# Output projection of attention moved from its own stage to the final combine, per tile of 128 tokens

### What is the reference?

```python
def reference(x, Wq, bq, Wk, bk, Wv, bv, Wo, gate_up_proj, down_proj, router_w):
    xn = _layernorm(x, axis=-1)                 # x: (4, 4096, 2048) f32
    s = attn(xn, Wq, bq, Wk, bk, Wv, bv, Wo)
    g = silu(ffn(xn, gate_up_proj, down_proj, router_w))
    return x + s * g

def attn(hidden_states, ...):                   # 32 query heads, 8 kv heads, head dim 64
    ...
    sim = einsum('bghnd,bhsd->bghns', q, k) + alibi_bias
    out = einsum('bghns,bhsd->bghnd', softmax(sim), v)
    out = out.transpose(0, 3, 2, 1, 4).reshape(b, n, Q_HEADS * d)
    return out @ Wo.T                           # the output projection, 2048 x 2048

def ffn(x, gate_up_proj, down_proj, router_w):  # 8 experts, hidden 1408, top 2
    ...
    def step(acc, per_expert):
        gup, dp, cw = per_expert
        gate, up = split(h @ gup.T, 2, axis=-1)
        y = silu(gate) * up @ dp.T
        return (acc + cw[:, None] * y, None)
    ...
```

### What was edited?

The stage of the projection and `SPS` are gone. Each attention slot is stored to `SPAOT` in DRAM once it is finished (64 stores of 128 KB). The four column blocks of `Wo` are loaded to `wo0` (behind the first block's down weights) and `wo1` (three blocks, behind the last gate/up matmul, in the place of `gupw`). In the combine TensorE computes one tile of 128 tokens at a time, all 2048 columns into four banks of PSUM, in two sets; VectorE multiplies out of PSUM. `aot` holds two of four chunks of 512 tokens. The gathers into `y1` and `y2` now wait for `sOut` and not for `sCm`, since the weighted sum and SiLU work in place in `y1`, and `gbuf` has one buffer. The first two pieces of gate/up weights are loaded during attention, the other two and the first tokens after it.

```diff
@@ -102,7 +102,7 @@
     XN = nc.dram_tensor("XN", [OWN, D], BF16, kind="Internal").ap()
     TOK = nc.dram_tensor("TOK", [NSUB * 128, 1], I32, kind="Internal").ap()
     YD = nc.dram_tensor("YD", [NSUB * 128, D], F32, kind="Internal").ap()
-    SPS = nc.dram_tensor("SPS", [16, 128, D], BF16, kind="Internal").ap()
+    SPAOT = nc.dram_tensor("SPAOT", [4, 128, 16, 512], BF16, kind="Internal").ap()
 
     es = contextlib.ExitStack()
...
@@ -263,27 +262,29 @@
 
         es5 = contextlib.ExitStack()
         sbuf5 = alloc(es5)
-        gupw = sbuf5("gupw", [128, 11, 4096], BF16)
+        dwnw = sbuf5("dwnw", [128, 4, 11, 512], BF16)
         xg = sbuf5("xg", [128, 2, D], BF16)
-        es4 = contextlib.ExitStack()
-        sbuf4 = alloc(es4)
-        sm = sbuf4("sm", [128, 8, 512], BF16)
-        woT = sbuf4("woT", [128, 2, 16, 512], BF16)
-        es4.close()
         xTb = sbuf5("xTb", [128, 16, 256], BF16)
-        dwnw = sbuf5("dwnw", [128, 4, 11, 512], BF16)
         he = sbuf5("he", [128, 11, 256], BF16)
         silu_t = sbuf5("silu_t", [128, 2, 256], BF16)
         yb = sbuf5("yb", [128, 4, 2, 512], F32)
+        es4 = contextlib.ExitStack()
+        sbuf4 = alloc(es4)
+        gupw = sbuf4("gupw", [128, 11, 4096], BF16)
+        wo0 = sbuf4("wo0", [128, 16, 512], BF16)
+        es4.close()
+
+        wo1 = sbuf5("wo1", [128, 3, 16, 512], BF16)
+        aot = sbuf5("aot", [128, 2, 16, 512], BF16)
         es5.close()
         es6 = contextlib.ExitStack()
         sbuf6 = alloc(es6)
         y1 = sbuf6("y1", [128, 2, D], F32)
         y2 = sbuf6("y2", [128, 2, D], F32)
-        gbuf = sbuf6("gbuf", [128, 2, D], F32)
-        sob = sbuf6("sob", [128, 2, D], BF16)
+        gbuf = sbuf6("gbuf", [128, D], F32)
         outb = sbuf6("outb", [128, 2, D], F32)
         es6.close()
+        woT = lambda n: wo0 if n == 0 else wo1[:, n - 1, :, :]
 
         bank = lambda i: pp[i // 2][:, i % 2, :]
         bankh = lambda i: bank(i).bitcast(BF16)
...
@@ -329,29 +330,36 @@
             e.wait_ge(sSc2, 512)
             e.dma_start(out=toki[:], in_=TOK.rearrange("(j p) o -> p (j o)", p=128),
                         allow_slow_non_contiguous=True).then_inc(sTi, 16)
-            for i in range(64):
-                n, m = i // 16, i % 16
-                e.wait_ge(sOe, i + 1)
-                e.dma_start(out=SPS[m, :, n * 512:(n + 1) * 512], in_=sm[:, i % 8, :]).then_inc(sSm[i % 8], 16)
-            for j in range(8):
-                e.wait_ge(sSm[j], 128)
+            for t in range(NSLOT):
+                o, c = t // 4, t % 4
+                e.wait_ge(sAo, t + 1)
+                e.dma_start(out=SPAOT[c, :, o, :], in_=aoT[:, o, c * 512:(c + 1) * 512]).then_inc(sAoSt[c], 16)
             barrier(e, 1)
             sp_moe(e)
             for i in range(16):
                 if i >= 2:
                     e.wait_ge(sOS[i % 2], 16 * (i // 2))
                 e.dma_start(out=outb[:, i % 2, :], in_=X[i * 128:(i + 1) * 128, :]).then_inc(sXL[i % 2], 16)
-                if i >= 2:
-                    e.wait_ge(sOut, i - 1)
-                e.dma_start(out=sob[:, i % 2, :], in_=SPS[i]).then_inc(sSB[i % 2], 16)
                 if i >= 1:
                     sp_out(e, i - 1)
+                if i % 4 == 0 and 4 <= i <= 8:
+                    e.wait_ge(sO, i)
+                    sp_aot(e, i // 4 + 1)
             sp_out(e, 15)
             e.wait_ge(sOS[0], 128)
             e.wait_ge(sOS[1], 128)
 
+        def sp_aot(e, c):
+            e.dma_start(out=aot[:, c % 2, :, :], in_=SPAOT[c]).then_inc(sAot[c % 2], 16)
+
         def sp_moe(e):
             for b in range(NBLK):
+                if b == NBLK - 1:
+                    for c in range(4):
+                        e.wait_ge(sAoSt[c], 256)
+                    e.wait_ge(sGU, 11 * NBLK)
+                    sp_aot(e, 0)
+                    sp_aot(e, 1)
                 for n in range(4):
                     for j in range(2):
                         e.wait_ge(sYe, b * 8 + n * 2 + j + 1)
@@ -398,26 +406,29 @@
                     e.wait_ge(sMv, 64 * (g - 1))
                     e.dma_start(out=tab[:, g % 2, :, :], in_=TAB[g]).then_inc(sTab[g % 2], 16)
             e.wait_ge(sQ, NSLOT)
-            for n in range(2):
-                e.dma_start(out=woT[:, n, :, :], in_=WO[n]).then_inc(sWO[n], 16)
             last_gup = e.to_reg(NE * 3 * 128 - 1)
             last_gul = e.to_reg(NE * 128 - 1)
             last_dwn = e.to_reg(NE * 4 * 128 - 1)
             e.wait_ge(sTi, 16)
             e.wait_ge(sIdx, 1)
+            pool_gate(e, 0, 0, last_gup, last_gul)
+            pool_gate(e, 0, 1, last_gup, last_gul)
             e.wait_ge(sAo, NSLOT)
+            barrier(e, 1)
             pool_tokens(e, 0)
-            pool_gates(e, 0, last_gup, last_gul)
-            for n in range(2, 4):
-                e.wait_ge(sO, 16 * (n - 1))
-                e.dma_start(out=woT[:, n % 2, :, :], in_=WO[n]).then_inc(sWO[n % 2], 16)
-            barrier(e, 1)
+            for c in range(4):
+                e.wait_ge(sAoSt[c], 256)
+            pool_gate(e, 0, 2, last_gup, last_gul)
+            pool_gate(e, 0, 3, last_gup, last_gul)
             pool_moe(e, last_gup, last_gul, last_dwn)
+            e.wait_ge(sGU, 11 * NBLK)
+            for n in range(1, 4):
+                e.dma_start(out=woT(n)[:], in_=WO[n]).then_inc(sWO[n], 16)
             for i in range(8):
                 e.wait_ge(sYs[i], 16 * NBLK)
             for i in range(16):
                 if i >= 2:
-                    e.wait_ge(sCm, i - 1)
+                    e.wait_ge(sOut, i - 1)
                 e.indirect_dma_start(out=y1[:, i % 2, :], out_offset=None, in_=YD,
                                      in_offset=bass.IndirectOffsetOnAxis(ap=slot_i[:, 0, i:i + 1], axis=0)
                                      ).then_inc(sY1[i % 2], 16)
...
@@ -431,20 +442,20 @@
                                      in_offset=bass.IndirectOffsetOnAxis(ap=toki[:, 2 * b + j:2 * b + j + 1], axis=0)
                                      ).then_inc(sXg, 16)
 
-        def pool_gates(e, b, last_gup, last_gul):
-            for p in range(4):
-                if b:
-                    e.wait_ge(sGU, (b - 1) * 11 + min(3 * p + 3, 11))
-                e.indirect_dma_start(
-                    out=gupw[:, 3 * p:min(3 * p + 3, 11), :].rearrange("p a x -> p (a x)"), out_offset=None,
-                    in_=GUP if p < 3 else GUL,
-                    in_offset=bass.IndirectOffsetOnAxis(ap=ig[:, b, p:p + 1], axis=0),
-                    bounds_check=last_gup if p < 3 else last_gul, oob_is_err=False).then_inc(sGW[p], 16)
+        def pool_gate(e, b, p, last_gup, last_gul):
+            if b:
+                e.wait_ge(sGU, (b - 1) * 11 + min(3 * p + 3, 11))
...
@@ -455,6 +466,8 @@
                         out=dwnw[:, n, :, :].rearrange("p a x -> p (a x)"), out_offset=None, in_=DWN,
                         in_offset=bass.IndirectOffsetOnAxis(ap=idw[:, b, n:n + 1], axis=0),
                         bounds_check=last_dwn, oob_is_err=False).then_inc(sDW[n], 16)
+                if b == 0:
+                    e.dma_start(out=woT(0)[:], in_=WO[0]).then_inc(sWO[0], 16)
 
 
         def pe_transpose_tile(e, T):
@@ -638,19 +651,22 @@
                         pe_q(e, s + LEAD, 4, 16)
                 if i >= LAG:
                     pe_pv(e, i - LAG)
-            e.wait_ge(sAo, NSLOT)
-            for i in range(64):
-                n, m = i // 16, i % 16
-                if m == 0:
-                    e.wait_ge(sWO[n % 2], 16 * (n // 2 + 1))
-                if i >= 4:
-                    e.wait_ge(sOe, i - 3)
-                for t in range(16):
-                    mm = e.matmul(bank(i % 4), aoT[:, t, m * 128:(m + 1) * 128], woT[:, n % 2, t, :],
-                                  start=(t == 0), stop=(t == 15))
-                mm.then_inc(sO, 1)
             barrier(e, 1)
             pe_moe(e)
+            e.wait_ge(sYe, 8 * NBLK)
+            for m in range(16):
+                if m % 4 == 0:
+                    e.wait_ge(sAot[(m // 4) % 2], 16 * (m // 8 + 1))
+                if m >= 2:
+                    e.wait_ge(sOut, m - 1)
+                for n in range(4):
+                    if m == 0:
+                        e.wait_ge(sWO[n], 16)
+                    for t in range(16):
+                        mm = e.matmul(pp[2 * (m % 2) + n // 2][:, n % 2, :],
+                                      aot[:, (m // 4) % 2, t, (m % 4) * 128:(m % 4) * 128 + 128],
+                                      woT(n)[:, t, :], start=(t == 0), stop=(t == 15))
+                mm.then_inc(sO, 1)
 
         def pe_tokens(e, b):
             e.wait_ge(sXg, 32 * (b + 1))
...
                     act_exp(e, i)
                 if u == 2 and s:
                     act_recip(e, s - 1)
-            for i in range(64):
-                e.wait_ge(sO, i + 1)
-                if i >= 8:
-                    e.wait_ge(sSm[i % 8], 16 * (i // 8))
```

(48 more changed lines are left out.)

### What did one profiled run look like?

The page is one execution under the profiler, slowest core; times in us unless marked ns, Lnnn a source line. Parts: engine busy times, 40 slices in busy tenths (PEclk is TensorE's granted clock), DMA queues, the critical chain, the costliest instruction groups (busy, mean ns, idle before and its releaser), DMA issues.

```text
span 2845.8 us, 43244 instructions; the slowest of 8 cores (2778.6 to 2845.8 us)
## 1 busy us (share of the span) xinstructions
PE 2262.7 (80%) x17104; PEld 1465.4 (51%) x17248; DVE 740.3 (26%) x1359; ACT 656.5 (23%) x1016; POOL 312.9 (11%) x332
## 2 busy tenths in 40 slices
PE   2887388888888799998999999979989999993000
PEld 1433144444444344775777667757767767772000
DVE  4453255655551000110111111101111111112555
ACT  1231155555563111111111111111111111111111
POOL 0001200000000000211111111111111111101110
PEclk8999699999988899999999999999999999997555
DMA  9331011010026721698989379992965931105998
GB/s 215 130 119 20 8 20 27 16 23 16 16 45 112 154 69 37 141 147 187 200 171 206 94 140 234 148 186 59 195 126 126 200 92 51 45 31 200 308 309 274
DMA packets 97909, 348.51 MB, mean 122 GB/s; under 512 B 32898, under 2 KB 41136, under 8 KB 78512
## 3 DMA queue, kind: packets, MB, share of 16 engines
q0 software_dynamic: 43648, 219.19, 39.2%
q1 hardware_dynamic: 54064, 126.55, 13.5%
HBM read 944.26 MB, written 81.83 MB: 361 GB/s over the span
## 4 chain that ended last, share of the span: by engine, by line
PE 71%; DMA 11%; DVE 6%; another core or an unknown queue 4%; issue 4%; ACT 3%; SPq 1%; DVEq 0%; ACTq 0%; POOL 0%; POOLq 0%
PE pp L694 16%; PE pp L679 16%; PE pp L681 16%; PE pp L547 7%; PE pp L649 6%; DMA OUT<-outb 6%; DMA xbuf<-X 2%; PE pp L494 2%; PE pp L586 2%; PE pp L664 2%; ACT eb L720 2%; PE pp L575 2%; DMA SPS<-sm 1%; PE pp L589 1%
## 5 line engine op out<-in xcount | busy, mean ns | idle before, releaser
L679 PE MATMUL pp<-xTb,gupw 128*128 128x256 bf16 x4048 | 886.5, 273 | 1.1 <-DVE xTb L956 1.1
L681 PE MATMUL pp<-xTb,gupw 128*128 128x256 bf16 x4048 | 886.5, 273 | 0.0
L694 PE MATMUL pp<-dwnw,he 128*128 128x512 bf16 x1978 | 451.0, 388 | 44.8 <-DMA dwnw<-DWN,idw 38.4
L947 DVE TENSOR_TENSOR he<-silu_t,pp 128x256 bf16<-128x256 bf16 x253 | 106.6, 421 | 1261.1 <-ACT silu_t L774 1252.3
L679 PEld LDWEIGHTS pp<-xTb,gupw 128*128 128x128 bf16 x4048 | 396.5, 98 | 49.6 <-issue 1.3
L681 PEld LDWEIGHTS pp<-xTb,gupw 128*128 128x128 bf16 x4048 | 396.5, 98 | 48.8 <-issue 0.2
L694 PEld LDWEIGHTS pp<-dwnw,he 128*128 128x128 bf16 x2024 | 199.7, 100 | 289.5 <-issue 67.6
L547 PE MATMUL pp<-xnT,wq 128*128 128x512 bf16 x1022 | 260.9, 402 | 56.3 <-DVE qT L832 54.6
L774 ACT ACTIVATE silu_t<-pp 128x256 bf16<-128x256 f32 x253 | 96.9, 383 | 776.7 <-PE pp L681 776.7
L720 ACT ACTIVATE eb<-pp,negc 128x672 bf16<-128x672 f32 (+9 forms) x256 | 227.1, 910 | 136.8 <-PE pp L575 136.4
L649 PE MATMUL pp<-woT,qT 128*128 128x512 bf16 x1003 | 227.2, 387 | 24.7 <-ACT sm L766 20.6
(11 more groups left out here) (153 smaller groups left out, 1331.1 us busy)
## 6 DMA issues: line engine op xcount, KB each, us to landing
YD<-yb SPq DMA_DIRECT2D x184, 256.0 KB, 3.6
xbuf<-X SPq DMA_DIRECT2D x18, 1024.0 KB, 7.4
outb<-X SPq DMA_DIRECT2D x16, 1024.0 KB, 7.8
OUT<-outb SPq DMA_DIRECT2D x16, 1024.0 KB, 12.7
wq<-WQ POOLq DMA_DIRECT2D x16, 512.0 KB, 5.0
XN<-xnb SPq DMA_DIRECT2D x16, 512.0 KB, 3.8
woT<-WO POOLq DMA_DIRECT2D x4, 2048.0 KB, 15.0
SPS<-sm SPq DMA_DIRECT2D x64, 128.0 KB, 1.8
```

The costliest lines, as they stand in the source:

```text
L679: e.matmul(bank(gi % 3)[:, 0:256], gupw[:, hg, k * 256:k * 256 + 128], xTb[:, k, :], start=(k == 0), stop=False)
L681: mm = e.matmul(bank(gi % 3)[:, 256:512], gupw[:, hg, k * 256 + 128:k * 256 + 256], xTb[:, k, :], start=False, stop=(k == 15))
L694: mm = e.matmul(bank(3 + d % 3), he[:, k, j * 128:(j + 1) * 128], dwnw[:, n, k, :], start=(k == 0), stop=(k == 10))
L947: e.tensor_tensor(he[:, hg, :], silu_t[:, gi % 2, :], bank(gi % 3)[:, 256:512], ALU.mult).then_inc(sHe, 1)
```

### How long did it take before?

| | |
|---|---|
| median of 3 runs | 3086.69 us (2857.96 to 3134.75) |
| the profiled execution | 2847.37 us, span of its slowest core 2845.8 us (cores 2778.6 to 2845.8) |
| busy share of the span | PE 80%, PEld 51%, DVE 26%, ACT 23%, POOL 11% |
| chain that ended last | PE 71%, DMA 11%, DVE 6%, ACT 3% |
| by line in that chain | L649 (the projection) 6%, OUT<-outb 6%, SPS<-sm 1% |
| 300 to 1100 us | PE busy 651.44 of 800.00, granted clock 0.92, DMA share 0.24, 46 GB/s |
| 1340 to 2600 us | PE busy 1199.64 of 1260.00, granted clock 0.99, DMA share 0.63, 134 GB/s |
| 2700 to 2846 us | PE busy 0, granted clock 0.50, DVE busy 76.90, DMA share 0.90, 291 GB/s |
| L694 (down) idle before | 44.8 us, of it 38.4 us until dwnw landed |

### Faster or slower?

Change in run time: -3.7%.

| | before | after |
|---|---|---|
| median of the runs | 2972.32 us (4 runs, 2848.19 to 3134.75) | 2750.22 us (4 runs, 2739.32 to 2851.52) |
| span of the slowest core, profiled | 2845.8 us | 2743.9 us |
| ratio after / before | | 0.9627, 95% interval 0.955 to 0.9703 |

The 3086.69 us of before is a median over two disturbed executions, and the ratio leaves such executions out on both sides. So the change made the kernel 3.7% faster, about 106 us. Against the profiled execution of before (2847.37 us) the forecast of 2665 us was a gain of 182 us, against the 3086.69 us a gain of 422 us.

What follows compares the result with a forecast made beforehand. It took TensorE to bound the old projection and DMA the combine. The terms were 2847 - 249 + 20 (combine) + 25 (loads ahead of the gathers) + 20 (start of the experts) = 2663 us; likeliest 2665 us, range 2600 to 2870 us.

Steps and rivals of the forecast that it cites:

- The projection's own stage: Projection stage before the experts: TensorE bound, nearly all of its 248.5 us on the path, so 249 us were taken off.
- The step that failed: Combine: 15.5 us of matmuls overlap 14.5 us of DMA per tile, period about 15.5 to 16.5 us, 15 to 30 us more.
- the traffic of `aot`: Combine: DMA traffic per tile stays the same, since the chunks of `aot` take the place of `sob`.
- TensorE's time for a tile: Combine: 64 matmuls at the old stage's pace, 248.5 / 1024 = 0.243 us each, give 15.5 us for a tile.
- The start of the combine: Ahead of the first gathers: about 60 us of `Wo` and `aot` loads, about 20 us hidden, 25 us charged.
- The start of the experts: After attention: token gather, second half of gate weights and the down weights are exposed, 20 us charged.
- The rival: Combine: clock stays at 0.50, tile 31 us, tail about 500 us, kernel about 2900 us or more; slower by over 2%: 0.04.
- The base of the forecast: Whole kernel: the sum of the charges started from 2847 us for the kernel before.

### Why was the prediction wrong?

The direction was right. The size was not: 2665 us was forecast, the kernel took 2750.22 us in the median, and the ratio to before was 0.9627 (0.955 to 0.9703), a gain of 3.7%.

**The main cause of the outcome** is a gain given back. The projection's own stage left the path as forecast (249 us were charged, 252.3 us measured on the slowest core, core 5), and 164 us came back, the largest part of it, 89.3 us, in the combine, whose period per tile rose from 14.2 to 20.2 us. Most of that is the dependence of the gathers. VectorE joins a tile (the weighted sum of its two gathered rows, which signals `sCm`) and later finishes it (multiplication and addition, which signals `sOut`). Before, GpSimd could gather tile i+1 once tile i-1 was joined, with its SiLU, multiplication and addition still to come. With SiLU in place in `y1`, the buffer comes free only when tile i-1 is finished (`sOut`). VectorE's program joins tile i+1 before it finishes tile i, so it stands still until that gather has landed. Only one pair of gathers is then in flight, and a period is the sum of 0.7 us of signal, 1.2 us of issue, about 11 us of landing, 2.4 us of weighted sum, and then, for the tile before, 2.4 us of multiplication and 2.3 us of addition: about 20 us, as from one addition at 2544.69 us to the next at 2564.71 us. With only the order on VectorE swapped, so that a tile is finished before the next is joined, the period was 14.2 us, the kernel 2658.12 us, its ratio to before 0.9292 (0.9273 to 0.9311). With fifteen of sixteen matmuls of the projection left out and the old order kept, the period was 20.4 us and the kernel 2740.84 us: TensorE had no part in it. And the kernel before, with its gathers made to wait for `sOut` and nothing else changed, went from 14.2 to 19.0 us a tile, 72 of the 89 us.

The Trainium skill, "DMA: Bandwidth & Descriptors", section "Anatomy of one DMA — SWDGE (gpsimd) path", states that DMA engines do not wait on semaphores: a wait is held by the issuing sequencer before dispatch. The trace agrees. The waits of the combine on core 5 (engine, line, waited for: us in total, times, longest) show GpSimd holding the gathers back, and VectorE waiting for what was sent late:

```profile
POOL y L432 <- DVE outb L988: 271.8, 14, 25.5
DVE y L972 <- DMA y<-YD,slot_i: 209.6, 15, 73.3
```

**The step that failed** was the one on the combine, "the two overlap, so I expect a period of about 15.5 to 16.5 us". It compared two loads, TensorE's 15.5 us and DMA's 14.5 us, took the larger, and never followed the semaphores around the loop. The diff had all that was needed, `sCm` turned into `sOut` on the gathers. Priced from the trace of before, the loop is 1.9 us of signal and issue, a gather of 13.1 us in the median, 2.4 us of weighted sum and 4.7 us of finishing, 22.1 us in series. The measured 20.2 us lay about 4 us above the forecast for each of 15 tiles, some 60 us. The same step put the traffic of `aot` at nothing, as its chunks take the place of `sob`. The bytes are the same, but two chunks of 2 MB come in one piece each inside the cycle, just ahead of a gather: those two turns took 27.6 us where the others took 20.2 us in the mean, 15 us in sum. No run left these two loads out, so that part is read from the times.

**TensorE's time for a tile** was mis-sized the other way. The 0.243 us for a matmul, from 248.5 / 1024, held a stall of the old stage, when stores of the projection stood behind loads of expert weights, and TensorE waited 20.6 us for evictions that waited for them. In the chain of waits of before on core 4:

```profile
884.69 8.50 PE pp L649 x31
893.28 0.61 ACT sm L766
893.94 40.53 DMA SPS<-sm
```

Unstalled it is 48.53 / 223 = 0.218 us, or 13.9 us for a tile. With VectorE's order swapped TensorE fits under the DMA's period, and the combine costs no more than before.

**The start of the combine** was charged 25 us for the loads of `Wo` and `aot` ahead of the first gathers, and cost 34.6 us. The forecast's own terms, 60 us of loads and 20 us of them hidden, leave 40 us, so the 25 us had no working behind it. The mechanism was as said: with the three loads of `Wo` left out, last down matmul to first addition took 28.9 us and not 66.3 us. They hold up the last stores of `YD`, which the gathers must wait for; the last of them took 40.36 us to land, where it took 3.60 us before (core 4) and 3.77 us without the three loads.

**The start of the experts** was charged 20 us, and the expert stage took 40.3 us longer on core 5. In the three other kernels with the same expert stage, run on another chip, it took 27 to 33 us longer than before, while the stage of the kernel before took the same on both chips (1452.2 and 1451.6 us). So some of the 40.3 us is spread between executions. It is spent early: counted from the first gate/up matmul, the first of the 23 blocks ended 12.5 us later than before, the second 25.6 us, the third 35.7 us. In the first 600 us of the stage, the waits for down weights grew from 23.3 to 35.5 us, and one wait for gate weights is new:

```profile
PE pp L710 <- DMA dwnw<-DWN,idw: 35.5, 9, 5.2
PE pp L695 <- DMA gupw<-GUP,ig: 11.0, 1, 11.0
```

The old projection had hidden the first expert's weights. The new wait of 11.0 us ends at 960.6 us, shortly after the load of `Wo`'s first block, issued at 883.1 us with 75.2 us to land, is done (958.3 us); the gate loads of the second block stand behind it in GpSimd's order. That it is this load was read from the times and not tried, and the rest of the 40.3 us wasn't divided further.

**The rival**, that gaps would keep TensorE at a granted clock of 0.50 and make a tile 31 us, came true only in part. The granted clock fell to 0.50 in the idle stretches and rose again within each tile; it was 0.83 in the mean over the combine, a tile took 16.46 us and not 31 us, and the clock was not what set the period: with a sixteenth of the matmuls the period was 20.4 us.

**The base of the forecast**: 2665 us was summed from 2847 us, the profiled execution. Held against the median of 3086.69 us it reads as a gain of 422 us, 13.7% and four times the measured one; nearly 240 us of that are the distance between the two bases and no effect of the change. Its own base gives 182 us, against about 106 us measured. With the terms as they came out on core 5 (-252.3, +40.3, +34.6, +89.3), the sum from that core's 2832.4 us closes at the measured 2743.9 us within 1 us.

### What carries over to other kernels?

When a change moves a buffer's release from an early step to a late one, walk the loop once by its semaphores, in each engine's program order, and add up what stands between two turns; comparing the busy time of the engines only gives a lower bound. A stage whose DMA share falls while its time grows, with no other engine full, is likely to have become a chain of latencies, and the engine that waits in it may be a victim: take its work away and see whether the time moves. And where two buffers are refilled late, finish the old tile before touching the new one: that order alone was worth 6 us for each of 15 tiles here.

### What did the hardware show that was not expected?

After an idle stretch of 11.00 us TensorE begins a tile at half pace: the granted clock was 0.50 from 2526.3 to 2529.3 us, the lower of its two levels (1.2 and 2.4 GHz), and 1.00 from 2532.3 to 2542 us. Weight loads start 0.43 us apart at first, and the 64 matmuls take 16.46 us where they take 13.9 us without idle time before them (timeline of after on core 5):

```profile
2526.34 16.46 PE L666 MATMUL pp<-wo,aot 128*128 128x512 bf16 x64 [11.00 <-DVE outb L988]
2526.72 0.15 PEld L666 LDWEIGHTS pp<-wo,aot 128*128 128x128 bf16 x1 [0.27 <-issue]
...
2527.15 0.15 PEld L666 LDWEIGHTS pp<-wo,aot 128*128 128x128 bf16 x1 [0.28 <-issue]
```

In the kernel with VectorE's order swapped the granted clock was 0.96 in the combine and not 0.83, so this cost went away with the waits that had caused it. Further, a store of 256 KB that SyncE issued about 20 us after 10 MB of loads landed after 40.36 us in place of 3.60 us. Six of the 10 MB were issued by another engine, GpSimd, and these were what held it up: with them left out and SyncE's own 4 MB kept, it landed after 3.77 us.
